# Zero rows in front of the expert regions, packed weight loads, centred expert rows, and a join of 256 tokens at a time on eight banks

**Trace summary.** One profiled execution on the slowest core, in us unless ns is written; L12 is line 12 of the kernel. 1 busy time (PEld: TensorE's weight loads), 2 busy tenths in 40 slices (PEclk: granted clock), 3 DMA queues, 4 the chain that ended last, 5 costly groups with the idle time before them and its releaser, 6 DMA issues.

```text
span 1201.2 us, 36411 instructions
## 1 busy us (share of the span) xinstructions
PE 1110.3 (92%) x12924; PEld 834.6 (69%) x12925; DVE 828.4 (69%) x2431; ACT 686.6 (57%) x1186; POOL 268.2 (22%) x371
## 2 busy tenths in 40 slices
PE   7999999999999999999999999998609999999964
PEld 4667677776677776776677766676408999999842
DVE  6655677777777777776777687876714666666667
ACT  4667777777777777777676767665303333333200
POOL 1011112112221122221112221222311222222233
PEclk9999999999999999999999999998858999999988
DMA  6112322231111111111001111011136222222165
GB/s 151 39 34 78 96 65 69 72 117 38 38 42 34 51 34 42 42 34 48 28 19 50 49 34 30 26 33 56 44 97 194 72 70 70 70 70 70 53 217 159
DMA packets 66597, 79.18 MB, mean 66 GB/s; under 512 B 14008, under 2 KB 52536, under 8 KB 66328
## 3 DMA queue, kind: packets, MB, share of 16 engines
q1 hardware_dynamic: 52680, 54.24, 16.4%
q0 software_dynamic: 6096, 15.66, 3.9%
...
## 4 chain that ended last, share of the span: by engine, by line
PE 85%; issue 6%; DVE 3%; DMA 2%; ACT 1%; POOL 1%; another core or an unknown queue 1%; SPq 0%; DVEq 0%; ACTq 0%; POOLq 0%
PE bank L1299 13%; PE quad L1309 11%; PE bank L1495 10%; PE quad L1507 9%; PE quad L1321 8%; PE sums L1332 6%; PE bank L1399 6%; PE bank L1446 4%; PE quad L1318 4%; PE bank L1292 3%; PE bank L1435 3%; PE bank L1467 2%; PE bank L1332 2%; PE bank L1416 1%; ACT probs L787 1%
## 5 line engine op out<-in xcount | busy, mean ns | idle before, releaser
L787 ACT ACTIVATE probs<-quad 125x1792 f32<-125x1792 f32 (+1 forms) x128 | 213.0, 1664 | 107.9 <-PE quad L1321 105.9
L1047 DVE TENSOR_REDUCE row_max_A<-quad 112x2 f32<-112x750 f32 x128 | 120.4, 940 | 87.5 <-PE quad L1309 84.0
L865 ACT ACTIVATE scored_half<-quad 112x750 bf16<-112x750 f32 (+1 forms) x160 | 131.6, 822 | 55.2 <-PE quad L1309 48.9
L1495 PE MATMUL bank<-tile_inT,tile_w 128*128 128x128 f32 x1008 | 124.3, 277 | 0.3 <-ACT tile_w L897 0.3
L1049 DVE TENSOR_REDUCE row_max_A<-scored_half 112x2 f32<-112x750 bf16 x128 | 118.9, 929 | 3.8 <-ACT scored_half L865 3.4
L1226 DVE TENSOR_SCALAR hiddenT<-bank,hidden_b 128x128 f32<-128x128 f32 x252 | 70.9, 344 | 73.1 <-PE bank L1495 73.1
L1495 PEld LDWEIGHTS bank<-tile_inT,tile_w 128*128 128x128 f32 x1008 | 118.9, 194 | 0.8 <-ACT tile_w L897 0.7
L1507 PE MATMUL quad<-output_w,hiddenT 128*128 x504 | 119.1, 380 | 0.0
L1309 PE MATMUL quad<-kT_A,qT_A 32*112 32x375 f32 x1024 | 115.3, 519 | 0.9 <-ACT probs L787 0.5
...
L1299 PE MATMUL bank<-ctxT,wxk 128*128 128x375 f32 x256 | 94.6, 493 | 7.8 <-DMA bxk<-in_bxk_dram 5.7
L694 POOL TENSOR_TENSOR inv_std_N<-moments_N,minus_half 112x1 f32<-112x1 f32 x32 | 17.6, 549 | 373.9 <-DVE moments_N L955 373.9
...
## 6 DMA issues: line engine op xcount, KB each, us to landing
...
```

Of the source, the lines that this page charges most:

```text
L787: act.activation(probs[0:rows, t.buffer("probs", step), :, :], quad[0:rows, :, 0:U * T], ACT.Exp, scale=SCALE).then_inc(taken[kind_of(step ...
L865: act.activation(scored_half[:, t.buffer("half", step), 0:RT // 2 * n].rearrange("t (r s) -> t r s", s=n), quad[0:T, RT // 2:RT, 0:n], ACT ...
L1047: dve.tensor_reduce(row_max["A"][:, i:P // 2:ROWS], quad[0:T, 0:RT // 2, 0:S], AX_X, ALU.max).then_inc(taken[kind], 1)
L1495: mm = pe.matmul(hidden_bank[k][:, f * P:(f + 1) * P], tile_w[:, k, c, f * P:(f + 1) * P], tile_inT[:, k, c, :], start=c == 0, stop=c == D ...
```

**Starting point.**

| | us |
|---|---|
| median of 3 runs | 1204.12 (1202.66 to 1204.47) |
| the profiled execution's own time | 1203.0 |
| its span | 1201.2 |
| PE busy | 1110.3 (92%) |
| DVE busy | 828.4 (69%) |
| ACT busy | 686.6 (57%) |
| POOL busy | 268.2 (22%) |

**Task.**

```python
x = x + tanh(g_xattn[0]) * attention(layernorm(x), ctx, ctx)     # 16 heads of 16
src = layernorm(x)
y = _ln(src + self_attention(src), ln1_g, ln1_b)
gates = softmax(y @ gW + gb)                                     # [3584, 8]
top2_scores, top2_idx = top_k(gates, 2)
w = (one_hot(top2_idx, 8) * top2_scores[..., None]).sum(1)
h = relu(einsum('nd,edf->enf', y, W1) + b1)
ff = einsum('ne,end->nd', w, einsum('enf,efd->end', h, W2) + b2)
x = x + tanh(g_ffn[0]) * _ln(y + ff, ln2_g, ln2_b)               # eps 1e-5
```

**Modification.**

- The zero rows lie in front of each region (its first 128 rows) and are stored when batch 5's input is loaded. An expert's last tile is moved back so that it ends at the region's last row; its first rows are then rows of an earlier tile or zero rows. A mark for each row of each tile (`row_is_new`), worked out once, sends repeated rows to the spill area.
- x1 has a DRAM buffer of its own; `kept` holds two rows for each token.
- All small vectors come packed, in one load of columns and one of rows; the loads of weights and contexts are steps of the written order (L.*, N.ctx), and FIRST and LAST are written anew.
- Expert rows are centred before they are scattered: the row times 256 minus its sum.
- The join takes 256 tokens at a time in 14 items, two neighbouring tokens in a partition, on eight banks. ScalarE squares the sum and accumulates the mean, eps coming from an extra column of the bank; GpSimd takes the power; VectorE does two operations, a scaling and an addition.

```diff
-KEPT, AT_X1 = TOP + 1, TOP
-SPILL = NB * T * KEPT
+SPILL = NB * T * TOP
 REGION = NB * T + P
-JT = NB * T // P
+JW = 2
+JT = NB * T // (JW * P)
-JOIN = Plan(JT, 8, JR, {"A": 0, "B": 1}, ["A.add", "B.norm"], {})
-X1_PARTS = 4
+JOIN = Plan(JT, 6, JR, {"A": 0, "S": 1}, ["A.add", "S.store"], {})
+X1_PARTS = 7
-        join_bank = [banks[0], banks[1], banks[2], sums]
+        join_bank = [banks[0], banks[1], banks[2], sums] + [quad[:, i, :] for i in range(4)]
...
-        W_COUNTS = {"K": 2, "Q": 2, "V": 1, "B": 5, "C": 17}
+        W_COUNTS = {"K": 2, "Q": 1, "V": 1, "B": 1, "R": 1, "C": 4}
...
 # SyncE
-                    elif step == "E.rank" and t.item("E") == LAST_KNOWN:
-
-                        sp.wait_ge(rows_zeroed, 5)
-                        sp.wait_ge(rows_known, 1)
-                        for e in range(E):
-                            row_no = sp.value_load(next_i[0:1, e:e + 1], min_val=e * REGION, max_val=e * REGION + (LAST_KNOWN + 1) * T)
-                            sp.dma_start(io["sent"][bass.ds(row_no, BEHIND), :].rearrange("(p r) (h d) -> p (r h) d", r=4, h=2),
-                                         zero_row[0:BEHIND // 4, :].unsqueeze(1).to_broadcast([BEHIND // 4, 8, SENT // 2])
-                                         ).then_inc(tails_zeroed, DMA)
+                if n == 5:
+
+                    sp.wait_ge(rows_zeroed, 5)
+                    for e in range(E):
+                        sp.dma_start(io["sent"][e * REGION:e * REGION + P, :].rearrange("p (h d) -> p h d", h=2),
+                                     zero_row[:, :].unsqueeze(1).to_broadcast([P, 2, SENT // 2])).then_inc(margins_zeroed, DMA)
...
             ATTENTION.run(sp, turn)
-            attention_over(sp)
+            sp.wait_ge(margins_zeroed, E * DMA)
             sp.wait_ge(table_ready, 1)
...
                     first = sp.value_load(table[0:1, bass.ds(n + NT, 1)], min_val=0, max_val=E * REGION - P)
+                    if t.base == 0:
+                        attention_over(sp)
...
-                    sp.dma_start(join_in[:, k, :, :], kept[bass.ds(n * P, P), 0:TOP, :]).then_inc(join_loaded[k], DMA)
+                    sp.dma_start(join_in[:, k, :, :, :].rearrange("p i r d -> p (i r d)"),
+                                 io["kept"][bass.ds(n * (JW * P * TOP), JW * P * TOP), :].rearrange("(p q) d -> p (q d)", q=JW * TOP)
+                                 ).then_inc(join_loaded[k], DMA)
...
 # GpSimd, scatter of stage E
-                        if t.item("E") > LAST_KNOWN:
-                            pool.wait_ge(tails_zeroed, E * DMA)
...
 # ScalarE, join
+                        act.activation(join_square[:, i, :], join_bank[k * JW + i][:, 0:D + 1], ACT.Square, scale=D ** -0.5,
+                                       accum_out=square_mean[:, k, i:i + 1]).then_inc(join_squared, 1)
...
 # VectorE, experts
-                    dve.tensor_scalar(is_spill[:, :], meta[:, 1:2], 0.0, spill_row[:, :], ALU.is_equal,
-                                      ALU.mult).then_inc(spill_steps, 1)
-                    dve.wait_ge(spill_steps, t.item("D", 3, 1))
-                    dve.tensor_scalar(spill_row[:, :], spill_row[:, :], float(P), None, ALU.add).then_inc(spill_steps, 1)
-                    dve.scalar_tensor_tensor(take_back[:, k, :], meta[:, 1:2], -1.0, is_spill[:, :], ALU.add,
-                                             ALU.add).then_inc(spill_steps, 1)
+
+                    dve.scalar_tensor_tensor(take_back[:, k, :], meta[:, 1:2], row_is_new[:, bass.ds(n, 1)], spill_to[:, bass.ds(n, 1)],
+                                             ALU.mult, ALU.add).then_inc(taken_back, 1)
                     dve.tensor_tensor(tile_sum[:, k, :], output_bank[k][:, 0:D], output_b[:, bass.ds(e * D, D)],
                                       ALU.add).then_inc(ex_taken["D.y"], 1)
                     dve.wait_ge(ex_taken["D.y"], t.item("D", 1, 1))
-                    dve.scalar_tensor_tensor(tile_out[:, k, :], tile_sum[:, k, :], meta[:, 0:1], tile, ALU.mult, ALU.add).then_inc(tile_done, 1)
+                    dve.scalar_tensor_tensor(tile_raw[:, k, :], tile_sum[:, k, :], meta[:, 0:1], tile, ALU.mult, ALU.add,
+                                             accum_out=raw_sum[:, k, :]).then_inc(row_summed, 1)
+                    dve.wait_ge(row_summed, t.item("D", 1, 1))
+
+                    dve.tensor_scalar(tile_out[:, k, :], tile_raw[:, k, :], float(D), raw_sum[:, k, :], ALU.mult,
+                                      ALU.subtract).then_inc(tile_done, 1)
...
 # VectorE, join
-                    dve.bn_stats(join_stats[:, t.slot("A"), :], join_bank[kA][:, 0:D]).then_inc(join_measured, 1)
...
-                    dve.scalar_tensor_tensor(join_gain[:, :], join_bank[kB][:, 0:D], join_moments[:, kB, 0:1], ln2_gain[:, :],
-                                             ALU.subtract, ALU.mult).then_inc(result_steps, 1)
...
-                    dve.bn_aggr(join_moments[:, kA, :], join_stats[:, t.slot("A"), :]).then_inc(join_measured, 1)
...
-                    dve.tensor_scalar(join_moments[:, kA, 1:2], join_moments[:, kA, 1:2], TOP * TOP * EPS, None, ALU.add).then_inc(join_steady, 1)
...
-                    dve.scalar_tensor_tensor(result[:, kB, :], join_gain[:, :], join_inv[:, kB, :], x1_in[:, bass.ds(t.item("B", D), D)],
-                                             ALU.mult, ALU.add).then_inc(result_steps, 1)
+                        dve.scalar_tensor_tensor(join_gain[:, i, :], join_bank[k * JW + i][:, 0:D], join_inv[:, k, i:i + 1], ln2_gain[:, :],
+                                                 ALU.mult, ALU.mult).then_inc(join_scaled, 1)
...
+                        dve.tensor_tensor(result[:, k, i, :], join_gain[:, i, :], x1_in[:, bass.ds(t.item("A", JW * D, i * D), D)],
+                                          ALU.add).then_inc(result_made, 1)
```

More of the change, by code:

```diff
@@ L178 @@
 ORDER = [
[4 rows of a table removed]
-    "F.oN", "C.yT"]
-FIRST = """
[L186 to L200, removed]
@@ L202 @@
-LAST = """
[L203 to L230, removed]
[4 rows of a table added]
@@ new lines @@
+    "N.ln+1", "F.oN", "C.yT"]
+FIRST = """
+    A.k0 N.ctx S.set S.mask A.k1 N.ln N.ln A.xT L.K A.k0 N.load A.q A.v0 A.xT N.load M.max0 L.Q A.q M.max1 A.k1 N.ctx
+    M.max2 L.V N.ln L.R A.v1 A.v0 L.B M.max3 A.v1 A.xT M.max0 M.mT A.k0 M.max1 W.gate0 B.s0 L.C0 A.v0 B.s1 L.C1 W.fold
+    M.max2 A.k1 M.max3 A.q B.s2 L.C2 M.mT L.C3 W.gate1 A.v1 B.s0 B.pv0 N.ln B.pv1 B.pv2 N.load N.load M.max0 A.xT A.k0
+    M.max1 F.oN A.q M.max2 N.ctx A.k1 M.max3 F.aT N.ctx N.ctx F.load W.gate2 B.s1 M.mT N.load N.load F.res A.v0 F.load
+    N.ln B.s2 F.out F.norm A.v1 B.s0 B.pv0 B.pv1 B.pv2 F.res M.max0 A.xT C.bias A.k0 M.max1 F.shift C.yT A.q M.max2
+    F.oN C.qk0 M.max3 A.k1 F.aT N.ln B.s1 M.mT A.v0 B.s2 F.out C.qk1 M.max0 B.pv0 B.pv1 B.pv2 F.norm M.max1 C.yT C.v
+    X.max A.xT N.load C.qk0 C.qk1 M.max2 A.k0 F.load F.load M.max3 N.ln X.mT A.v1 B.s0 A.v0 B.s1 F.oN F.res A.k1 B.s2
+    M.mT C.v A.q D.s N.ctx B.pv0 B.pv1 N.ctx B.pv2 M.max0 F.aT A.v1 C.bias M.max1 N.load A.k0 M.max2 A.xT F.out F.norm
+    B.s0 A.v0 X.max N.ln N.load D.pv C.yT B.s1 N.load X.mT N.ctx C.qk0 C.qk1 F.shift M.max3 B.pv0 B.pv1 B.s2 F.res
+    F.oN F.shift A.q E.oN X.max B.pv2 F.load F.aT M.mT F.load F.load D.s X.mT F.out N.ctx A.k1 F.shift B.s0 F.norm
+    F.load A.xT C.v N.ln D.pv D.s F.res F.oN A.q A.v1 M.max0 C.yT N.ctx F.res C.bias A.k0 N.load N.ctx M.max1 F.aT
+    A.k1 M.max2 E.aT F.out B.s1 F.shift E.oN F.load E.out C.qk0 C.qk1 F.norm M.max3 B.pv0 B.pv1 B.s2 E.norm M.mT A.v0
+    E.gate M.max0 A.xT A.v1 X.max B.pv2 D.pv E.pick F.res B.s0 E.rank X.mT A.q C.bias C.v D.s N.ln F.oN C.yT A.k0
+    N.load N.ctx M.max1 F.aT A.k1 M.max2 E.copy E.aT F.out B.s1 F.shift E.oN F.load E.out C.qk0 C.qk1 F.norm M.max3
+    B.pv0 B.pv1 B.s2 E.norm M.mT A.v0 E.gate M.max0 A.xT A.v1 X.max B.pv2 D.pv E.pick F.res B.s0 E.rank X.mT A.q
+    C.bias C.v D.s N.ln F.oN C.yT""".split()
@@ new lines @@
+LAST = """
+    C.bias N.ctx E.copy A.k0 M.max1 F.aT A.k1 B.s1 E.send E.aT A.v0 M.max2 B.pv0 B.pv1 M.max3 E.oN E.out B.s2 M.mT
+    F.out E.send C.qk0 M.max0 B.pv2 D.pv B.s0 F.oN A.k0 A.k1 E.norm M.max1 F.aT E.copy F.norm C.v B.s1 A.xT N.load
+    N.load N.load F.out C.qk1 M.max2 E.aT A.v1 M.max3 C.yT E.out B.s2 M.mT E.gate A.v0 X.max C.bias N.load E.oN A.q
+    A.v1 E.norm B.s0 B.pv0 B.pv1 B.pv2 N.ln E.pick F.res F.res M.max0 X.mT C.qk0 A.k0 M.max1 E.aT C.v E.copy D.s
+    E.rank E.out F.norm C.bias C.qk1 E.send B.s1 E.gate A.xT A.k1 D.pv X.max F.oN A.q F.shift B.s2 E.pick E.oN N.ln
+    A.v0 C.yT M.max2 F.aT X.mT B.pv0 M.max3 E.norm B.pv1 B.pv2 D.s M.mT A.xT N.ln A.k0 N.ctx A.k1 M.max0 E.rank
+    F.shift C.qk0 C.qk1 B.s0 F.oN F.out C.v X.max D.pv B.pv0 F.norm M.max1 F.aT C.yT A.v1 M.max2 X.mT A.v0 E.send
+    F.load M.max3 E.aT C.qk0 D.s E.gate E.oN C.qk1 F.res E.pick E.out B.s1 C.bias M.mT F.out D.pv B.s2 E.norm A.xT A.q
```

(153 more changed lines are left out.)

133 lines of the change are left out of this document (63 added, 70 removed), and 8 rows, old and new, of the table ORDER.

**Forecast.** TensorE was taken to fill attention and pace the experts, transfers and TensorE to bind the join. 20.8 + 1 + 11 + 1.5 − 0.3 = 34 us, from 1204 to 1170 us, range 1160 to 1180.

**Outcome.** The edit saved 3.5% of the run time.

| | before | after |
|---|---|---|
| median | 1204.2 us (1202.28 to 1207.29, 8 runs) | 1162.47 us (1159.57 to 1164.48, 8 runs) |
| ratio | 1 | 0.9652 (95% interval 0.9637 to 0.9667) |
| span of the profiled execution | 1201.2 us | 1157.3 us |

What follows compares the result with a forecast made beforehand.

Steps and rivals of the forecast that it cites:

- The handover from attention to the experts: Between attention and experts: zero stores no longer hold the last scatter, so the experts start near 881.5, 20.8 us gained.
- a shorter pause: At the experts' start: a shorter pause, together with the table value read before the wait, gives about 1 us more.
- The rival: At the handover, for the late-stores run: new order of last batches shortened it; stores cost under 6 us; no chance given.
- the table value read before the wait: At the experts' start: reading this value earlier, together with a shorter pause, gives about 1 us more.
- The experts: Expert layer: VectorE swaps two small operations for a pass and a sum; TensorE's pace stays, last tile pays 0.3 us.
- The join: Last stage: near 37 us where 48 passed, 11 us gained, with the first load landing a little later.
- The first step: In the join: VectorE, busy 31.89 of 36 us, binds; statistics move to ScalarE, leaving 27 us for all 28.
- the size of the limit put in its place: In the join: TensorE at 1.18 us each, 33 us, and transfers at 313 GB/s, 35 us, bind near 37 us.
- Attention: Attention: packed loads gain 1 to 2 us at the start; the steps and matmuls stay, only order at both ends differs.
- an earlier bias: At the start of attention: packed loads give the first projection its bias earlier, 1 to 2 us gained.
- nothing past the start would change: In attention after the start: same steps and matmuls, TensorE fills it nearly everywhere, so no gain was counted.
- The strongest way to end slower: In attention: 18 hand-ordered batches each stall TensorE 2.2 us more, costing 40 us, to 1210 us; slower given 0.02.

**Why the prediction was right, and where its terms were off.**

Direction and range were right, and the main mechanism too: 34 us forecast, 41.7 measured, the time inside the range of 1160 to 1180 near its lower end. The sum was not right term by term. Against the 43.9 us by which the profiled executions differ, the shortfall is 9.9 us: the join gave 4.2 us more and attention 7.0 more than forecast, the handover 0.8 and the experts 0.5 less. The two large misses lie on the same side, and only the width of the range held them.

**The handover from attention to the experts, forecast at 20.8 us and 1 more for a shorter pause, took 21.0 us off, and it is the main cause of the outcome.** Before, eight stores of zeros (2.9 MB) were issued once batch 29 had been routed, and GpSimd's scatters of the last two batches waited for them, one of them for 22.55 us. After, from the last routing rows to the last scatter took 2.23 us instead of 22.41, and to the experts' first transpose 5.12 instead of 5.93. With such late stores and the wait for them put back, into a buffer that nobody reads, the changed kernel lost 20.9 us, half of the gain. The rival, that the new order of the last batches shortened the handover, would have lost less than 6. Of the 1 us, 0.8 came, but not from the shorter pause: with the late stores back, TensorE stood still for 16.8 us and the same stretch took the same 5.12 us. That leaves the other reason given, the table value read before the wait, which was not tried alone. Nor did the first matmuls run faster after the shorter pause: sixteen of the expert layer took 3.78 us at a granted clock of 0.51 after pauses of 4.17 and 3.16 us, and 3.39 us at 0.55 after the pause of 25 us before, against 1.95 us for sixteen later on.

**The experts, forecast 0.3 us slower, were 0.8 us slower.** VectorE's one more pass of 0.35 us fits into its idle time; TensorE's pace per tile is the same, 3.73 us. The last tiles cost 0.4 us, close to the forecast; the other 0.4 are those slower first matmuls.

**The join, forecast at 11 us, gave 15.2.** The first step was right: VectorE bound the stage, and its work was the cost. With the statistics alone put back on VectorE, everything else of the new join kept, the stage took 51.8 us instead of 40.5, at 1.34 to 1.46 us for 128 tokens with hardly a gap on the engine. What failed is the size of the limit put in its place, 33 us of TensorE and 35 us of transfers, near 37 together. TensorE was charged 1.18 us for 128 tokens from a mean over 21 tiles of the kernel before. These lines of its trace and the last one, of the changed kernel's, show what was in that mean:

```profile
1148.12 5.21 PE L1521 MATMUL bank<-join_in,ident 128*128 128x256 f32 x12 [7.30 <-DMA join_in<-kept_dram]
...
1171.53 1.13 PE L1521 MATMUL bank<-join_in,ident 128*128 128x256 f32 x4 [0.62 <-DVE join_gain L1266]
```

```profile
1133.28 3.72 PE L1522 MATMUL quad<-join_in,ident 128*128 128x256 f32 x16 [0.53 <-DMA join_in<-kept_dram]
```

The first twelve matmuls took 5.21 us, or 1.74 for each four, at a granted clock of 0.52, and come once in a stage. Most others stood alone in groups of four between waits, at 1.13 us, where sixteen in a row take 0.93 for each four. All 28 tiles took 27.9 us in the changed kernel, its slow first twelve (4.91 us) included. The transfers were charged 11 MB at 313 GB/s inside the stretch in which TensorE works. But 315 GB/s flowed for 30 us, 9.5 MB, and the rest moved before TensorE's first matmul and after its last. Nor was 313 GB/s a ceiling:

```profile
1130.00:1145.00 15.00, 14.12 (x61) 10.76 (x59) 11.59 (x29) 6.55 (x28) 8.06 (x15) 1.00 0.99 382
```

From TensorE's first matmul (1120.07) to VectorE's last result (1153.2) the stage took 33.2 us, where 37 were forecast and 48 had passed before.

The prediction said nothing of the step to 256 tokens at a time beyond the later first load. With 128 tokens at a time the kernel was 12.9 us slower, as if the size of the transfers mattered. These runs show no such cost: with the store on ScalarE's queue three items behind instead of one, 128 tokens were as fast (ratio 0.9659 against 0.9652). The wait for the result stood in ScalarE's own order ahead of the next square and left only two tiles in flight, at 1.38 us for each 128 tokens where the longest step of that ring, the power on GpSimd, was 0.75 us. The Trainium skill, page "DMA: Bandwidth & Descriptors", section "Anatomy of one DMA — SWDGE (gpsimd) path", says of a DMA's start: "any semaphore wait happens on the issuing sequencer before dispatch". The trace agrees for ScalarE's queue too: squares stood 0.64 and 0.98 us behind such a wait.

**Attention, forecast at 1 to 2 us, gave 8.5 in the profiled executions, and here two steps failed.** The first is that the gain at the start would come from an earlier bias. The first projection waited 5.7 us for its bias before, 4.9 in the changed kernel, and 5.6 with packed loads in the old order, so that step was worth 0.1 to 0.8 us. What went away is a wait of 2.1 us for the second context, behind many small loads. With the old order and packed loads batch 9 was routed 2.6 us earlier than before; in the changed kernel it was 2.9.

The second is that nothing past the start would change, a term that the prediction put at nothing. The last batch was routed 8.5 us earlier in the changed kernel, and 5.0 to 8.7 us earlier in four profiles with the same attention; 5.6 of the 8.5 came at the end. What gave them is open. With the order of before put back at both ends it was routed 3.6 us later than in the changed kernel, but only 0.1 us later than in one of those four profiles, and the intervals of the ratios (0.9682 and 0.9652) overlap. So a worth of the order, which the prediction priced only as a risk, is likely at most and not shown. Another 2.3 us at the end came without any change of order and stay unexplained. The clock gives no clear answer: in the windows of 25 us from 775, 800 and 825 us it was 0.93, 1.00 and 0.86 before, and 1.00, 0.91 and 0.95 in the kernel with packed loads and the same order.

The strongest way to end slower, 2.2 us more of stall in each hand-ordered batch, did not occur: TensorE was busy for 52.6 of the first 60 us against 51.3 before, and for 93.4 of the 100 us from 750 to 850 against 92.2.
